# Moving the semaphore signals of TensorE's products from the matmuls to its sequencer

## What was changed

The last matmul of each product now raises a semaphore of TensorE's own (turned_pe, up_pe, down_pe). TensorE's sequencer waits for that semaphore at a later place in its program and then raises the semaphore on which the other engines wait. For the transpose and the up product of one step that place is ahead of the second column block of the next up product; for the down product it is ahead of the third. After the last step the signals are given behind the products themselves. The order of the products, what the other engines do and what GpSimd's stores wait for are unchanged.

```diff
--- before.py
+++ after.py
@@ -209,6 +209,7 @@
         esum_rdy, einv_rdy, row_rdy = sem("esum_rdy"), sem("einv_rdy"), sem("row_rdy")
         scattered = [sem(f"scattered{gr}") for gr in range(NG)]
         held = sem("held")
+        turned_pe, up_pe, down_pe = sem("turned_pe"), sem("up_pe"), sem("down_pe")
         listing, list_rdy, pad0_rdy, padded = sem("listing"), sem("list_rdy"), sem("pad0_rdy"), sem("padded")
         xt_in = [sem(f"xt_in{j}") for j in range(LANES)]
         y_out = [sem(f"y_out{q}") for q in range(OUT_LANES)]
@@ -641,17 +642,33 @@
                 pe.wait_ge(xt_in[j], 16 * (m + 1))
                 if not isinstance(m, int) or m * LANES + j >= 2:
                     pe.wait_ge(xT_rdy, m * LANES + j - 1)
-                nc.tensor.transpose(bank[j % 2][:, 0:P], xt[:, j, 0:D], identf[:, :]).then_inc(xT_mm, 1)
+                nc.tensor.transpose(bank[j % 2][:, 0:P], xt[:, j, 0:D], identf[:, :]).then_inc(turned_pe, 1)
+
+            def tell(done, count, signal):
+
+                pe.wait_ge(done, count)
+                pe.sem_inc(signal, 1)
 
             def up(m, j):
 
-                t = m * LANES + j
+                static, t = isinstance(m, int), m * LANES + j
                 pe.wait_ge(xT_rdy, t + 1)
                 pe.wait_ge(Wt_rdy, t + 1)
                 for c in range(2 * H // P):
+                    if c == 1 and (not static or t >= 1):
+                        tell(up_pe, t, h_mm)
+                        if not static:
+                            tell(turned_pe, t + LEAD, xT_mm)
+                        elif m == 0:
+                            for v in turned(t - 1):
+                                tell(turned_pe, v + 1, xT_mm)
+                        elif t - 1 + LEAD < NT:
+                            tell(turned_pe, t + LEAD, xT_mm)
+                    if c == 2 and (not static or t > LAG):
+                        tell(down_pe, t - LAG, y_mm)
                     i = mm(bank[2 + j % RING][:, c * P:(c + 1) * P], Wt[:, j % RING, c * P:(c + 1) * P],
                            xT[:, j % RING, :], start=True, stop=True)
-                i.then_inc(h_mm, 1)
+                i.then_inc(up_pe, 1)
 
             def down(m, j, w):
                 t = m * LANES + j
@@ -670,7 +687,7 @@
                     i = mm(product_bank(m, j)[:, 0:D], g[:, j % RING, c * P:(c + 1) * P],
                            w2_sb[:, ds(w + c * D, D)],
                            start=c == 0, stop=c == H // P - 1)
-                i.then_inc(y_mm, 1)
+                i.then_inc(down_pe, 1)
 
             def weights_of(m):
 
@@ -715,8 +732,9 @@
             w = weights_of(0)
             weigh(N_TILES - 1)
             pe.wait_ge(w_in, 48)
-            turn_x(0, 0)
-            turn_x(0, 1)
+            for j in range(2):
+                turn_x(0, j)
+                tell(turned_pe, j + 1, xT_mm)
             for j in range(LANES):
                 step(0, j, w)
             pe.wait_ge(place_rdy, NG)
@@ -735,8 +753,11 @@
             w = weights_of(M_TILES - 1)
             for j in range(LANES):
                 step(M_TILES - 1, j, w)
+            tell(up_pe, NT, h_mm)
+            tell(down_pe, NT - LAG, y_mm)
             for j in range(LANES - LAG, LANES):
                 down(M_TILES - 1, j, w[LIST0 + j])
+                tell(down_pe, NT - LANES + j + 1, y_mm)
 
 
         @block.scalar
```

## What the kernel has to compute

```python
x = x + attention(layernorm(x), w_q, w_k, w_v, w_o)        # causal, softmax, no mask within the past
h = layernorm(x).reshape(4096, 128)
scores = softmax(h @ gate_w.T)
top_scores, sel = top_k(scores, 2)
for each token n and each choice e = sel[n, k]:
    y = (silu(h[n] @ w1[e]) * (h[n] @ w3[e])) @ w2[e]       # 128 -> 256 -> 128
    out[n] += top_scores[n, k] * y
x = x + out
```

## Baseline

| | |
|---|---|
| time, median of 3 runs | 268.64 us (267.01 to 268.95) |
| profiled execution: its own time, its span | 266.46 us, 264.6 us |
| busy in the span: TensorE matmul, VectorE, ScalarE, GpSimd | 231.4, 193.9, 138.2, 168.9 us |
| mean granted TensorE clock of the profiled execution | 0.963 |

### One profiled run, no edit

The page is one execution under the profiler, slowest core; times in us unless marked ns, Lnnn a source line. Parts: engine busy times, 40 slices in busy tenths (PEclk is TensorE's granted clock), DMA queues, the critical chain, the costliest instruction groups (busy, mean ns, idle before and its releaser), DMA issues.

```text
span 264.6 us, 6440 instructions
## 1 busy us (share of the span) xinstructions
PE 231.4 (87%) x1769; PEld 205.7 (78%) x1770; DVE 193.9 (73%) x893; ACT 138.2 (52%) x369; POOL 168.9 (64%) x214
## 2 busy tenths in 40 slices
PE   7989999999968989899986997999999999999400
PEld 6856788778947668586876997999999999999300
DVE  3469998877669799976768679957576766998702
ACT  2256765556534646464666474647565564764000
POOL 5433268783686888486366777777775766677720
PEclk9999999999997999999997999999999999999955
DMA  7999101110010111041023334443332336941963
GB/s 211 324 331 305 25 24 42 41 43 20 22 54 20 41 46 41 31 123 45 10 69 88 85 99 116 126 130 101 93 103 81 101 84 186 296 144 48 319 191 119
DMA packets 31210, 28.95 MB, mean 109 GB/s; under 512 B 4168, under 2 KB 25680, under 8 KB 31184
## 3 DMA queue, kind: packets, MB, share of 16 engines
q1 hardware_dynamic: 25216, 18.80, 25.8%
q0 software_dynamic: 4352, 9.05, 10.0%
q10 hardware_dynamic: 1616, 0.79, 1.0%
HBM read 16.40 MB, written 12.22 MB: 108 GB/s over the span
## 4 chain that ended last, share of the span: by engine, by line
PE 67%; DVE 10%; POOL 6%; ACT 5%; issue 5%; DMA 4%; ACTq 1%; POOLq 1%; SPq 0%
PE scores L652 11%; PE turned L652 11%; PE weighed L599 9%; PE scores L550 9%; PE weighed L670 6%; PE mixed L670 5%; PE turned L573 4%; POOL expert_rows L451 4%; PE mixed L563 3%; PE scores L644 2%; PE mixed L564 2%; DMA choice_rows<-ysb,ycol 2%; DMA TL<-L_attn_w_o 1%; ACT TL L753 1%; ACT Pr L769 1%
## 5 line engine op out<-in xcount | busy, mean ns | idle before, releaser
L464 POOL DMA_INDIRECT choice_rows<-ysb,ycol x72 | 70.8, 984 | 27.7 <-DVE ysb L1086 11.8
L451 POOL DMA_INDIRECT expert_rows<-rows,slots x64 | 64.7, 1011 | 27.4 <-issue 12.5
L780 ACT ACTIVATE Wt<-W 128x512 f32 x72 | 44.6, 624 | 15.5 <-issue 15.5
L599 PE MATMUL weighed<-TL,PT 128*128 128x136 f32 x288 | 40.1, 285 | 2.4 <-DVE X L890 1.4
L652 PE MATMUL scores<-xT,Wt 128*128 128x128 f32 x288 | 39.2, 280 | 1.2 <-issue 0.8
L599 PEld LDWEIGHTS weighed<-TL,PT 128*128 128x128 f32 x288 | 36.0, 192 | 3.5 <-issue 1.8
L652 PE MATMUL turned<-xT,Wt 128*128 128x128 f32 x288 | 38.2, 276 | 0.0
L550 PE MATMUL scores<-XX,TL 128*128 128x512 f32 (+3 forms) x96 | 37.1, 495 | 1.0 <-ACT TL L753 1.0
L652 PEld LDWEIGHTS scores<-xT,Wt 128*128 128x128 f32 x288 | 35.9, 196 | 1.8 <-issue 1.3
L652 PEld LDWEIGHTS turned<-xT,Wt 128*128 128x128 f32 x288 | 35.0, 192 | 0.0
L1071 DVE COPY xT<-scores 128x128 f32<-128x128 f32 x72 | 20.6, 287 | 16.9 <-PE scores L644 16.2
(11 more groups left out here) (144 smaller groups left out, 434.8 us busy)
## 6 DMA issues: line engine op xcount, KB each, us to landing
xt<-expert_rows SPq DMA_DIRECT2D x72, 66.0 KB, 1.8
XX<-choice_rows SPq DMA_DIRECT2D x16, 256.0 KB, 3.3
W<-L_ffn_w SPq DMA_DIRECT2D x2, 1024.0 KB, 8.9
choice_rows<-ysb,ycol POOLq DMA_INDIRECT x72, 2.4
X<-L_attn_in_features SPq DMA_DIRECT2D x2, 512.0 KB, 7.9
expert_rows<-rows,slots POOLq DMA_INDIRECT x64, 2.4
out<-X SPq DMA_DIRECT2D x4, 256.0 KB, 5.2
expert_rows<-padrows SPq DMA_DIRECT2D x1, 528.0 KB
```

What stands on the lines that cost most here:

```text
L451: nc.gpsimd.indirect_dma_start(xs, bass.IndirectOffsetOnAxis(ap=slots[:, u, k:k + 1], axis=0), rows[:, u % ROWS_RING, k, :], None).then_in ...
L464: nc.gpsimd.indirect_dma_start(yb, bass.IndirectOffsetOnAxis(ap=ycol[:, q, 0:1].bitcast(u32), axis=0), ysb[:, q, :], None).then_inc(y_out[ ...
L599: i = mm(pO[:, 0:VG], PT[:, u % 2, kt * P:(kt + 1) * P], TL[:, keys_of(u)[0] + PAIR * kt, P:], start=kt == 0, stop=kt == blocks(u) - 1)
L780: copy(Wt[:, j % RING, :], W[:, ds(w * (SET // WIDE), SET)], ACT.Copy).then_inc(Wt_rdy, 1)
```

## Timing with the edit

Slower: a run takes 4.1% more time than it did.

The changed kernel takes 277.74 us (median of 10 runs, 276.73 to 280.34) and the kernel before 266.97 us (10 runs, 266.46 to 268.95). The ratio is 1.0407, with a 95% interval of 1.0367 to 1.0447: 10.8 us slower.

A forecast was written before the change was run, and what follows sets the result against it. It took TensorE, busy throughout the expert loop, as the bound. To 268.64 us it added 2.6 us for waits over some 64 steps and 0.3 us for the last products: 271.5 us, range 267.5 to 278.

The forecast's parts named there:

- the direction: Whole kernel: the change makes it slower; slower by over 1% had chance 0.50, faster by over 1% 0.06.
- the 2.9 us that I added: Whole kernel: 2.6 us for TensorE's waits in the loop steps and 0.3 us for the last products.
- a hole of 0.12 us in each of 64 steps: Expert loop: upper end of TensorE's assumed idle time per step, 8 us over some 64 steps.
- a small hole in every step: Ahead of the third column block, TensorE waits for its own down product: 0.04 us per step, 2.6 us in all.
- the prediction's own counter-argument: Expert loop: two queued column blocks cover wake-up and signal, TensorE stays gapless, 268.8 us; within 1% had chance 0.44.
- Off the path: Expert loop: silu starts about 0.5 us later at no cost, since g is wanted two steps later, a transposed tile three.
- the last down products: End of the tiles: the last products no longer follow each other freely, which adds 0.3 us.

## Looking back

### Why the prediction had the sign and missed the size

I forecast 271.5 us, 267.5 to 278, from a base of 268.64 us. Measured were 277.74 us, 10.8 us above the 266.97 us of the kernel before: the direction was right, the loss nearly four times as large as the 2.9 us that I added. That 277.74 us still lies in the range is luck: its upper end rested mainly on a hole of 0.12 us in each of 64 steps, and the ordinary steps have no hole.

**The main cause.** TensorE's sequencer must run about 1.1 us ahead of the array at the head of each loop pass, because it stands there for a load of 12 registers (0.85 us) and for the issue of the first product. In the kernel before it did: the load began 1.1 us before the matmuls ran out. The changed kernel makes the sequencer wait in the middle of each step for the down product just ahead. The load then begins 0.05 to 0.2 us before the matmuls run out, and TensorE stands 0.9 to 1.1 us at each loop head, once in eight tiles. With these waits alone, and every signal as before, the kernel took 271.64 us (4.3 us more than before). With the same waits asking for the product of one step earlier it took 266.57 us, no slower than before. With the register load taken out of the loops, the changed kernel lost the hole at the loop head (one run, 273.93 us). So the waits make 4.3 of the 10.8 us; the rest comes from signal instructions and late signals, below.

**The step that failed first: a small hole in every step.** I charged the wait at 0.04 us in each of 64 steps, 2.6 us. From the fourth step of a pass on, a step is still 1.45 us long: the two column blocks that are queued cover wake-up and signal, as the prediction's own counter-argument had it. The loss lies at the loop heads and in the first steps behind them, and I never asked what else the sequencer does between two matmuls. The durations within one step can't show it; the load of the offsets could be read from the trace of the kernel before, 1.1 us ahead of a pass.

**The second term that was missing: a sequencer without a lead pays for each instruction.** Three signal instructions per step added to the kernel before cost nothing (266.31 us). Behind the waits they made it 274.22 us, 6.6 us over its runs of before where the waits alone were 4.3 us over theirs: the first up product behind a head takes 1.35 us for 1.13 us, and its step 1.77 us for 1.52 us, presumably because there TensorE works at the pace at which its sequencer issues: in the changed kernel without the load in its loops the first step behind a head still took 1.75 us.

**"Off the path": wrong.** I put the later start of ScalarE and VectorE at about 0.5 us in every step and called it free. In ordinary steps silu began only 0.1 us later (1.2 us behind the start of its up product, for 1.1 us). But in the last step of a pass the signal stands behind the register load in the sequencer's program, and silu begins 2.5 us behind its up product (204.70 to 207.24; PEq is TensorE's sequencer):

```profile
207.24 0.38 ACT L806 ACTIVATE sil<-turned 128x256 f32<-128x256 f32 x1 [1.90 <-PEq L650]
```

Late signals are not free: with signals still later (1.87 us in ordinary steps) and no wait and no signal instruction on TensorE, the kernel took 278.52 us. They take the sequencer's lead too, because ahead of a down product it waits until VectorE has scaled the one of two tiles earlier (ysb). That ysb in the timeline, and the sequencer's wait (EVENT_SEMAPHORE: count, duration in ns, start) in the view of its line, first in the kernel before, then in the one with the still later signals:

```profile
196.80 0.34 DVE L1086 TENSOR_SCALAR ysb<-mixed,ycol 128x128 f32<-128x128 f32 x1
L660 PEldq EVENT_SEMAPHORE  x1: 51/51/51, 197.2 to 197.2; - x1
```

```profile
204.53 0.34 DVE L1100 TENSOR_SCALAR ysb<-mixed,ycol 128x128 f32<-128x128 f32 x1
L673 PEldq EVENT_SEMAPHORE  x1: 51/51/51, 204.9 to 204.9; - x1
```

In both the wait ends right behind the ysb (197.14 and 204.87), and the register load begins 0.9 to 1.0 us behind it (198.2 and 205.8). So this ysb set the sequencer's lead in the kernel before, and where it came later the lead shrank to 0.4 us. In the changed kernel the load begins 1.8 us behind the ysb, but 1.1 us behind the down product that the added wait asks for (204.87 to 206.0).

What the waits and signal instructions leave of the loss is 10.8 - 6.6 = 4.1 us by unrounded medians, each against its own runs of before, or 277.74 - 274.22 = 3.5 us directly. In the loops that is lateness; elsewhere it holds besides the waits for the transposes of the first eight tiles and for the last products, which the two kernels with waits lack. The stretches show where, from the start of the up product of one tile to that of another, in us, in one profiled execution of each kernel:

| stretch | before | waits alone | waits and signal instructions | changed |
|---|---|---|---|---|
| start to tile 0 | 135.25 | 135.53 | 135.61 | 135.91 |
| tile 0 to 8 | 15.54 | 15.58 | 15.55 | 17.25 |
| tile 8 to 16 | 13.60 | 13.36 | 13.55 | 14.10 |
| tile 16 to 64, the loops | 70.19 | 75.07 | 77.31 | 78.82 |
| tile 64 to 71 | 9.89 | 9.89 | 9.97 | 9.97 |
| tile 71 to the end | 20.1 | 20.2 | 20.8 | 19.4 |

Of the 10.8 us of the span, 8.6 us lie in the loops: 4.9 us by the waits, 2.2 us more by the signal instructions behind them, 1.5 us more by lateness. A further 1.7 us lie in the first eight tiles, where the signal of the third up product stands, in TensorE's program, behind matmuls that count tokens per expert and wait for VectorE: its silu starts 4.2 us behind it (138.45 to 142.67), for 1.1 us before. The kernel with the still later signals, which has them only from the ninth tile on, took 15.50 us there. Another 0.5 us lie in the next eight.

Within one pass of the changed kernel all three are seen. In the timeline of the third step behind a head, TensorE's down product takes 0.1 us longer behind this chain, in which ScalarE had stood for its own load:

```profile
209.57 0.63 ACT L801 ACTIVATE Wt<-W 128x512 f32 x1 [1.95 <-issue]
...
210.11 0.37 ACT L806 ACTIVATE sil<-scores 128x256 f32<-128x256 f32 x1
...
210.51 0.42 DVE L1100 TENSOR_TENSOR g<-sil,scores 128x256 f32<-128x256 f32 x1 [1.05 <-ACT sil L806]
210.84 0.35 DVE L1107 TENSOR_SCALAR ysb<-weighed,ycol 128x128 f32<-128x128 f32 x1
...
211.44 0.71 PE L687 MATMUL weighed<-w_sb,g 128*128 x4
```

That ysb ends at 211.19 and frees the bank of the down product, which takes 0.71 us for the usual 0.61 us; the next up product starts 1.55 us behind this step's own instead of 1.45 us.

**The end.** I added 0.3 us for the last down products, which no longer follow each other freely. They came 1.1 us apart, but cost nothing: GpSimd's stores there are 1.3 us apart in both kernels, and the last one begins 7.8 us behind the last up product in both. That the whole stretch took 19.4 us for 20.1 us is not clear of chance: with three signal instructions per step added to the kernel before and nothing changed at its end, it took 19.5 us.

**What stays open.** No run moved the ysb that sets the lead by itself. That lateness alone, at the size that it has in the changed kernel, costs what the subtraction gives it was not run by itself either, nor were the waits of the first eight tiles parted from it.

### What to carry to other kernels

An engine that is 100% busy in a loop may owe that to its sequencer's lead, and the lead is spent where the instruction stream has work of its own, here the register load at a loop head. A signal that the sequencer gives also waits for whatever the sequencer stands for. Before you make an engine wait for its own result, find the longest such place in the trace, see how far ahead of the array it starts, and wait for a result that is older than that. A wait for the product one step earlier was free here; a wait for the one just ahead cost 4.3 us.

### What the runs showed of the hardware

Loading 12 registers kept TensorE's sequencer for 0.85 to 1.04 us, and about 1.1 us passed from the load's start to the first matmul behind it. The Trainium skill, on the page "Runtime: NRT & Kernel Launch" under "Instruction fetch mechanics", puts a register load at about 200 ns per register. The page speaks of loads from device memory (HBM); by its figure twelve registers would take an estimated 2.4 us. Here they come from wcol, a tile on the chip, and the trace shows about 0.07 us per register. With its load taken out of the loops the changed kernel lost the hole at the loop head altogether (the step up to it was 1.45 us long).

The kernel before was at its limit without showing it: at the repeated loop heads the load began 1.1 to 1.3 us before the matmuls ran out, and about 1.1 us is what it needs. Its busy shares, 15.00 of 15.00 us for TensorE's matmuls, told nothing of that.

The sequencer's wait instructions were recorded with 0.05 us each; what the added ones cost was the lead: 4.3 us where they asked for the product just ahead, nothing where they asked for that of one step earlier.
